# The gated second bias of the experts, computed from bf16 high and low parts

**Profiler page.** How to read it: one execution, slowest core, us unless ns; L and a number is a source line. 1 busy time by engine, 2 the same in 40 slices (tenths; PEclk the granted TensorE clock), 3 DMA queues, 4 the chain that set the end, 5 groups by cost and what they waited for, 6 DMA issues and landing times.

```text
span 758.8 us, 17187 instructions
## 1 busy us (share of the span) xinstructions
PE 583.1 (77%) x6427; PEld 404.8 (53%) x6427; DVE 567.2 (75%) x1719; ACT 411.0 (54%) x789; POOL 126.1 (17%) x158
## 2 busy tenths in 40 slices
PE   2758998625255820083689999999999999999997
PEld 2433444312154620083586777766577777777776
DVE  5766788989979359997965656566588778787775
ACT  2647885678396432275335656554545545455452
POOL 3000442504000000000046777500000000000000
PEclk9979998955577985586758999999999999999999
DMA  8100000000010000050000000000000000010000
GB/s 223 38 0 3 2 3 1 2 0 0 1 55 2 2 2 0 0 147 22 0 1 1 2 2 1 2 2 1 5 12 3 15 0 14 0 42 0 15 1 16
DMA packets 19548, 12.10 MB, mean 16 GB/s; under 512 B 1084, under 2 KB 18328, under 8 KB 19480
## 3 DMA queue, kind: packets, MB, share of 16 engines
q1 hardware_dynamic: 19480, 11.22, 5.3%
HBM read 9.12 MB, written 2.10 MB: 15 GB/s over the span
## 4 chain that ended last, share of the span: by engine, by line
PE 63%; DVE 25%; ACT 8%; issue 2%; SPq 1%; DMA 1%; DVEq 0%
PE PS L1581 8%; PE PS L1583 8%; PE PS L1582 8%; PE PS L1565 7%; PE PS L1566 7%; PE PS L1567 7%; DVE A L1110 3%; DVE Bm L1081 3%; PE PS L1388 3%; PE PS L1398 2%; ACT Bm L578 2%; DVE hmm L1001 2%; DVE hmm L1002 2%; PE PS L1494 1%; PE PS L1407 1%
## 5 line engine op out<-in xcount | busy, mean ns | idle before, releaser
L661 ACT ACTIVATE A<-PS,small_t 128x512 f32<-128x512 f32 x256 | 168.6, 688 | 124.7 <-PE PS L1567 123.2
L1581 PE MATMUL PS<-kT_w,A 128*128 128x128 bf16 x1024 | 174.8, 219 | 0.0
L1582 PE MATMUL PS<-kT_w,A 128*128 128x128 bf16 x1024 | 174.8, 219 | 0.0
L1583 PE MATMUL PS<-kT_w,A 128*128 128x128 bf16 x1024 | 174.8, 219 | 0.0
L1206 DVE TENSOR_TENSOR A<-A 128x512 bf16<-128x512 f32 x192 | 123.4, 689 | 12.0 <-ACT A L661 10.8
L1581 PEld LDWEIGHTS PS<-kT_w,A 128*128 128x128 bf16 x1024 | 100.2, 98 | 11.4 <-issue 4.8
L1582 PEld LDWEIGHTS PS<-kT_w,A 128*128 128x128 bf16 x1024 | 100.2, 98 | 6.6
L1583 PEld LDWEIGHTS PS<-kT_w,A 128*128 128x128 bf16 x1024 | 100.2, 98 | 0.0
L1565 PE MATMUL PS<-A,xn_w 128*128 128x512 bf16 (+1 forms) x256 | 98.5, 385 | 0.0
L1566 PE MATMUL PS<-A,xn_w 128*128 128x512 bf16 (+1 forms) x256 | 98.4, 384 | 0.0
L1567 PE MATMUL PS<-A,xn_w 128*128 128x512 bf16 (+1 forms) x256 | 98.4, 384 | 0.0
(11 more groups left out here) (320 smaller groups left out, 1164.8 us busy)
## 6 DMA issues: line engine op xcount, KB each, us to landing
slab<-in_L_ffn_w_dram SPq DMA_DIRECT2D x16, 256.0 KB, 3.0
xs<-in_x_dram SPq DMA_DIRECT2D x4, 512.0 KB, 6.1
cs<-in_ctx_dram SPq DMA_DIRECT2D x4, 512.0 KB, 6.6
out_dram<-xs SPq DMA_DIRECT2D x8, 256.0 KB, 2.3
Bm<-in_L_ffn_W_dram SPq DMA_DIRECT2D x2, 256.0 KB, 3.6
onw_b<-n_L_xattn_outnorm_w_dram SPq DMA_DIRECT2D x1, 64.0 KB
ab_b<-in_L_ffn_b_dram SPq DMA_DIRECT2D x1, 64.0 KB
b2blk<-in_L_ffn_b_dram SPq DMA_DIRECT2D x4, 4.0 KB
```

The costliest lines, as they stand in the source:

```text
L661: act.activation(hf[:, e % 2, c, :], bank(c), ACT.Gelu_apprx_tanh, bias=b1).then_inc(S["h_gelu"], 1)
L1581: pe.matmul(o, hh[:, e % 2, c, t], w2h[:, e, c, :], start=(c == 0 and k == 0), stop=False, skip_group_check=True)
L1582: pe.matmul(o, hh[:, e % 2, c, t], w2l[:, e, c, :], start=False, stop=False, skip_group_check=True)
L1583: ins = pe.matmul(o, hl[:, e % 2, c, t], w2h[:, e, c, :], start=False, stop=(c == NC - 1), skip_group_check=True)
```

**Starting point.**

| | us |
|---|---|
| median of three runs | 757.93 |
| lowest and highest run | 757.78, 758.24 |
| the profiled execution, its own time | 760.47 |
| span of the profile | 758.8 |
| PE busy in the span | 583.1 |
| DVE busy | 567.2 |
| ACT busy | 411.0 |

**Reference program.**

```python
logits = jnp.einsum('bld,ed->ble', x, gate_weight)
kth_val = jnp.sort(logits.reshape(-1))[expert_k - 1]
mask = (logits >= kth_val).astype(x.dtype)
gates = logits * mask
h = jax.nn.gelu(jnp.einsum('bld,ehd->bleh', x, w1) + b1, approximate=True)
y = jnp.einsum('bleh,edh->blde', h, w2) + b2.T[None, None]
out = jnp.einsum('blde,ble->bld', y, gates)
```

**Modification.** The gates and the bias are each split into a bf16 high part and a bf16 low part, and the product is made in one bf16 pass over 96 rows: rows 0 to 31 are gate high x bias high, rows 32 to 63 gate low x bias high, rows 64 to 95 gate high x bias low.

- DVE, behind the gates: two copies of all gates into `gparts` as bf16 (columns 0 to 31 and 64 to 95 of each group), a wait, and the subtraction that gives the low part (columns 32 to 63).
- POOL, behind its last low part of block 1: `b2blk` (now 96 rows) as bf16 into `b2parts`, and for rows 64 to 95 the low part.
- PE: all eight transposes in a row, bf16, 128 x 96 each, behind `outputs(2, 0)`; then two products (96 x 128 with 96 x 512) in each of the steps e = 2 to 5, between `hidden` and `outputs`, into banks 6 and 7. No turns e = 8 and e = 9.
- ACT: one copy of 96 x 1024 bf16 (all transposed gates) in place of eight of 32 x 128; two copies of 128 x 512 behind the gelus of each of the steps 2 to 5.
- SP: twelve loads into `b2blk` in place of four.

The diff, without the declarations of names that it also changes:

```diff
-            for k in range(4):
-                sp.dma_start(b2blk[8 * k:8 * k + 8, k, :], m_b2).then_inc(S["b2_in"], 16)
+            for copy in range(3):
+                for k in range(4):
+                    r = 32 * copy + 8 * k
+                    sp.dma_start(b2blk[r:r + 8, k, :], m_b2).then_inc(S["b2_in"], 16)
...
+            b2f = b2blk[:].rearrange("p k d -> p (k d)")
+            pool.wait_ge(S["b2_in"], 16 * 12)
+            link(pool.tensor_copy(b2parts, b2f))
+            pool.tensor_tensor(b2parts[64:96], b2f[64:96], b2parts[64:96], ALU.subtract).then_inc(S["b2_split"], 1)
...
-            for e in range(1, E + 2):
-                if e < E:
-                    gelu(NS, e)
-                if e - 1 < G4:
-                    act.wait_ge(S["gt_turned"], e)
-                    act.activation(gtT[:, (e - 1) % 2, :], PS[0:32, 6, 0:P], ACT.Copy).then_inc(S["gt_kept"], 1)
-                if e >= 2:
-                    act.wait_ge(S["gb_done"], e - 1)
-                    act.activation(gbias[:, 512 * (e - 2):512 * (e - 1)], bank(7), ACT.Copy).then_inc(S["gb_kept"], 1)
+            for e in range(1, E):
+                gelu(NS, e)
+                if e == 1:
+                    act.wait_ge(S["gt_turned"], 1)
+                    act.activation(gpT, bias_bank_b[0:96], ACT.Copy).then_inc(S["gt_kept"], 1)
+                elif e <= 5:
+                    for g in (2 * e - 4, 2 * e - 3):
+                        act.wait_ge(S["gb_done"], g + 1)
+                        act.activation(gbias[:, 512 * g:512 * g + 512], bank(6 + g % 2), ACT.Copy).then_inc(S["gb_kept"], 1)
...
                 ts(gts, gts, tg[:, 3:4], None, ALU.mult).then_inc(S["gates_ready"], 1)
+                dve.wait_ge(S["gates_ready"], 1)
+                by_group = gts.rearrange("p (g k) e -> p g (k e)", g=G4)
+                dve.tensor_copy(gparts[:, :, 0:32], by_group)
+                dve.tensor_copy(gparts[:, :, 64:96], by_group).then_inc(S["gh_ready"], 1)
+                dve.wait_ge(S["gh_ready"], 1)
+                dve.tensor_tensor(gparts[:, :, 32:64], by_group, gparts[:, :, 0:32], ALU.subtract).then_inc(S["gl_ready"], 1)
...
-            def gated_bias(e):
-                if e - 1 < G4:
-                    if e >= 2:
-                        pe.wait_ge(S["gt_kept"], e - 1)
-                    pe.transpose(PS[0:32, 6, 0:P], gts[:, 4 * e - 4:4 * e, :].rearrange("p b e -> p (b e)"), identf[:]).then_inc(S["gt_turned"], 1)
-                if e >= 2:
-                    if e >= 3:
-                        pe.wait_ge(S["gb_kept"], e - 2)
-                    pe.matmul(bank(7), gtT[:, (e - 2) % 2, :], b2blk[:].rearrange("p k d -> p (k d)"), start=True, stop=True).then_inc(S["gb_done"], 1)
+            def turn_gates():
+                pe.wait_ge(S["gl_ready"], 1)
+                for g in range(G4):
+                    ins = pe.transpose(bias_bank_b[0:96, P * g:P * g + P], gparts[:, g, :], identb[:])
+                ins.then_inc(S["gt_turned"], 1)
+
+            def gated_bias(g):
+                if g == 0:
+                    pe.wait_ge(S["gt_kept"], 1)
+                    pe.wait_ge(S["b2_split"], 1)
+                if g >= 2:
+                    pe.wait_ge(S["gb_kept"], g - 1)
+                pe.matmul(bank(6 + g % 2), gpT[:, P * g:P * g + P], b2parts, start=True, stop=True).then_inc(S["gb_done"], 1)
...
-            for e in range(1, E + 2):
-                if e < E:
-                    hidden(NS, e)
-                if e == 1:
-                    pe.wait_ge(S["gates_ready"], 1)
-                    pe.wait_ge(S["b2_in"], 64)
-                gated_bias(e)
-                if e < E:
-                    outputs(NS, e - 1)
+            for e in range(1, E):
+                hidden(NS, e)
+                if 2 <= e <= 5:
+                    gated_bias(2 * e - 4)
+                    gated_bias(2 * e - 3)
+                outputs(NS, e - 1)
+                if e == 1:
+                    turn_gates()
             hidden(NS + 1, 0)
             outputs(NS, E - 1)
```

More of the change, by code:

```diff
@@ L163, in program @@
         mb1_n = Bm[0:E * NC, 9344:9472]
-        b2blk = sb("b2blk", [32, 4, D])
+        b2blk = sb("b2blk", [96, 4, D])
         small_t = sb("small_t", [P, 92])
@@ L197, in program @@
         gts = A[:, 15616:15872].rearrange("p (b e) -> p b e", b=B)
-        gtT = A[0:32, 15872:16128].rearrange("p (s t) -> p s t", s=2)
+        gparts = A[:, 0:384].bitcast(BF16).rearrange("p (g w) -> p g w", g=G4)
+        gpT = A[0:96, 384:896].bitcast(BF16)
+        b2parts = A[0:96, 896:1152].bitcast(BF16)
         sel = sb("sel", [P, 16])
@@ L222, in program @@
             "x4_turned", "x4_kept", "x4_split", "logits_done", "count_ready", "count_all", "gates_ready", "late_added", "bias_added", "gb_kept",
-            "gt_turned", "gt_kept", "gb_done", "gb_added", "h_ready", "h_gelu", "h_low_pool", "h_low_dve", "y_ready",
+            "b2_split", "gh_ready", "gl_ready", "gt_turned", "gt_kept", "gb_done", "gb_added", "h_ready", "h_gelu", "h_low_pool", "h_low_dve", "y_ready",
             "y_added", "stored")}
@@ L234, in bankb @@
             return PS[:, n, 0:256].bitcast(BF16)
+        bias_bank_b = PS[:, 6, :].bitcast(BF16)
         def g4(ap, g):
```

**Forecast.** PE was taken to bound the kernel from 480 us on. Removing 12.48 us of excess and adding 2.29 of new work gains 10.19: 757.93 - 10.19 = 747.7 us, range 747.0 to 749.8.

**Outcome.** Faster: a run takes 1.2% less time than it did.

The changed kernel takes 749.64 us (median of four runs, 749.07 to 751.28), the kernel before 758.09 (four runs, 757.78 to 758.94): ratio 0.9883, with the 95% interval 0.9866 to 0.9901, so 7.5 to 10.2 us less, 8.9 in the middle of the interval and 8.45 by the medians. Predicted were 747.7 us and a gain of 10.19. The time lies in the range (747.0 to 749.8), 1.9 us above the forecast and near what rival 1 gave, 749.4.

The account below looks back on a forecast made before the run.

Parts of the forecast that it names:

- rival 1: `hidden(3, 0)` behind block 2: the clock's 1.70 us doesn't come back, giving 749.4 us; chance 0.12.
- The cost of the new work: On PE in block 2: eight bf16 transposes 0.46 us, eight bf16 products 1.73, form changes 0.1; together 2.29 us.
- changeovers: On PE in block 2: five places where the matmul form changes, at 0.02 us each, 0.1 us.
- Rival 2: PE's bf16 work in block 2 costs its upper ends, weight loads bare, transposes like f32: 749.7 us; chance 0.08, or part.
- f32 passes and turns: PE around block 2: f32 passes within steps (0.11 + 6.34 + 1.27 us) and turns with no step (3.06) go.
- 12.48 us of excess: PE's eight steps around block 2 take 54.64 us against 42.16 without bias work; all of the difference goes.
- 1.70 (the clock): `hidden(3, 0)` behind block 2 takes 4.29 us at half clock instead of 2.59; the change recovers 1.70 us.
- 0.5 us of scatter: Whole-kernel time: a run's scatter of 0.5 us, used to set the range; three runs lay within 0.46 us.
- No cost on DVE, ACT, POOL and SP: Their added work stays hidden behind PE: DVE 1.25 us, ACT 1.06, POOL at most 1.0 each, SP's loads counted nothing.
- rival 3: DVE's casts and waits behind the gates cost over 4.5 us, so `outputs(2, 1)` waits; 748.7 us at 5.5; chance 0.03.
- rival 4: PE's clock falls during block 2; 770.5 us if steps 2 to 5 run at 1.2 GHz; chance 0.02.
- rival 5: PE meets a new wait, on gates or POOL's parts, about as long as the saving: 757.9 us; chance 0.02.

Follow-up runs that it names:

- the first experiments: Included the changed kernel again (749.64 us), the kernel before with twelve loads (758.75) and with all transposes first in f32 (757.37), against 759.14 of before.
- third median: The changed kernel run again with nothing altered, four runs: 750.71 us against 759.26 of the kernel before, ratio 0.9874.
- the other test: The changed kernel with its twelve second-bias loads issued late, behind the FFN weights and the attention result's first block: 749.94 us, ratio to before 0.9875.
- the f32 order: The kernel before, still f32, with all eight transposes behind `outputs(2, 0)` and two products in each of steps 2 to 5: 757.37 us against 759.14.
- the turns without idle time: The kernel before with its last f32 product in bank 6 instead of 7, so PE skips the wait for ACT's copy: 756.85 us against 759.26.

**Why the prediction was right, and where it was off.**

**What bounds the kernel: right.** Wherever PE was spared or burdened in the stretch, no other engine took the time back: DVE and ACT wait for PE behind it as before, and 208.18 us follow where 208.20 did.

**The cost of the new work: right.** 2.29 us were costed, 2.19 measured: eight transposes 0.45 (0.46), eight products four times 0.44 (1.73), changeovers nothing (0.1). Rival 2, the upper ends, is out: 0.22 us a product leaves no room for a weight load beside it. The 80 ns a transpose that I had estimated from the Trainium skill (TensorE: Matmul & The Clock Gate, the section on LDWEIGHTS) would have made 0.64 us; 0.45 were measured, 0.056 each as for 128 columns. That section gives a load's own time, and the record of a 96-column load is indeed the longer one, 123 ns against 95 to 98 for 128 columns, but eight such loads within 0.45 us can only lie under the running matmuls. Taking a load's time for the spacing was the error of that estimate, which the sum did not use.

**What goes: right for f32 passes and turns, wrong for the clock.** Of the 12.48 us of excess, 10.79 are there in each profile of before, and all of it went. The term of 1.70 us, the fall of the clock in `hidden(3, 0)`, was mis-sized: it is in one profile out of five, and I read it from the one that had it. The step that failed is the sum's "and 1.70 (the clock)", counted as if each run had it. Taken at the one in five, it is worth 0.3 us, and the gain 8.60 + 0.3 = 8.9 us, an estimate that fits the ratios (0.9883, 0.9882 and 0.9874: 8.9, 9.0 and 9.6 us). Their intervals, 1.3 to 2 us to either side, don't test the 0.3. Against the 10.3 of a fall in every run, all three middles lie below it, but the first interval only just excludes it (it ends at 10.2), and the others take it in. This is rival 1, as it was put: "The unprofiled runs may not have had that loss". It had 0.12, which was too little for a loss read from a single execution. By the Trainium skill (TensorE: Matmul & The Clock Gate, the section on what is actually happening) the place of a transition varies from run to run; here it also varied whether a fall came at all: it did in one profile of five.

**The scatter: wrong, and the range held partly by luck.** The prediction leant on three runs within 0.46 us, against rival 1 and for its 0.5 us of scatter. The 23 runs of before in the first experiments span 756.38 to 762.05, with a median of 759.14 where the prediction started from 757.93, and the changed kernel's third median, 750.71, lies outside the range. So a time near 749.4 is no proof of rival 1 by itself; what speaks for it are the profiles.

**No cost on DVE, ACT, POOL and SP: right.** DVE 0.93 us (1.25), ACT 1.02 (1.06), POOL 0.60 and 1.15 (I had at most 1.0 for each, which the second exceeds; 1.75 together are under the 2.0), all without PE waiting. SP's eight loads put the FFN weights off by 4.1 us, not by 6.1; the kernel before with twelve loads bounds their cost at 1.1 us, and the other test is too wide to add to that.

**Rivals 3, 4 and 5: out.** PE is busy in all of the 44.35 us, so neither DVE nor anyone else keeps it waiting, and the granted clock is 1.00 through them.

**What stays open.** Whether the idle time or the lone f32 passes let the clock fall, since no variant that had only one of them showed it, in one profile each; and how often it falls in unprofiled runs, whose clock at that place isn't seen. One in five is a count of five profiles, and the timed variants don't agree on more: the 2.2 us that the f32 order gained would fit a fall in one run of before out of five, the 2.2 us of the turns without idle time a fall in three out of four, both within their scatter. A cost of the loads at the start of up to 1 us is open too, as said. The last half microsecond between 8.9 and the medians' 8.45 of the first comparison is within its interval.

**What to carry to other kernels.**

Where one engine bounds a stage, measure the stage from one step's first instruction to the next, within one profile, and compare these stretches rather than spans: here they repeat to 0.02 us where the clock does not fall, while the program's start scatters by 4 us. A fall of the clock read from one profile is a term with a chance, not a fixed cost; profile the same kernel again before counting it. Small f32 products between bf16 work are worth splitting into high and low parts stacked along the contraction: one pass of 0.22 us took the place of 1.05. The product of the two low parts is left out by this.

**What the hardware showed that I had not expected.**

- The same instructions with the same idle time of 0.69 us are followed by a fall to 0.50 of the clock for a loss of 1.70 us in one profile, and by none in four.
- An f32 product of 32 x 512 costs 1.05 us alone between bf16 work, and two in a row 1.91, so 0.96 each; four steps in a row with two of them each left the granted clock at 1.00 in the one profile of them.
- A bf16 transpose from 96 columns runs at 0.056 us, like one from 128, though its weight load is recorded as longer (123 ns against 95 to 98):

```profile
L1611 PEld LDWEIGHTS PS<-identb,A x8: 123/123/123, 498.1 to 498.5; 128*96 128x96 bf16 x8
L1611 PE MATMUL PS<-identb,A x8: 219/219/219, 498.1 to 498.5; 128*96 128x128 bf16 x8
```
